# Rotary swaps in halves and a new job order for a hand-scheduled attention and expert kernel

## The chip, the cores and the metric

One Trainium2 (trn2) chip, one core. The metric is the time of one execution on the device, in microseconds (us). Lower is better.

## The reference, cut to what matters

The input is 4 sequences of 1024 tokens with 128 channels. It is normalised, and two branches read the result: a causal attention with squared scores and a decay, and a mixture of 7 experts with 2 chosen per token and one shared expert. Both are added to the input.

```python
q, k = _rope(q), _rope(k)            # 16 query heads, 8 key heads of 64, T = 1024
s = jnp.einsum('bthd,bshd->bhts', q, k) * scale
logits = 2 * jnp.log(jnp.abs(s) + 1e-30) + log_G[:, :, :, None] - log_G[:, :, None, :]
a = jnp.exp(where(mask, logits, -inf) - m)          # m = max over s
y = jnp.einsum('bhts,bshd->bthd', a, v) / (sum(a) + 1e-6)
y = (y - mean(y)) / jnp.sqrt(var(y) + 1e-9) * ln_w
out = x + y.reshape(B, T, 1024) @ w_proj + experts(xn)
```

`_rope` multiplies a head by cosines and adds its partner half, multiplied by sines. The kernel lays the 64 channels of a head out as two halves of 32 partitions, so that the partner half lies 32 partitions away. No engine is asked to move data across partitions for it: four DMAs swap neighbouring groups of 32 partitions.

## The kernel before

All is float32. After a set-up (norms, routing, shared expert) the main loop runs over 32 *pairs* p = 0..31 of query heads; two pairs in a row share their keys (index u = p // 2). A pair has 10 score steps k = 0..9, so s = 10p + k. PE (TensorE) takes the steps two at a time. A *batch* on PE is: two score steps (`scores`, L713), then the side jobs of the batch (`side`, L521 for products, L516 for transposes), then the value products of the two steps before (`values`, L742). The text numbers batches within a pair b0, b4, b8, b12, b16, by the clock of the tables, in which a pair is 20 ticks long.

The ten steps of a pair are four windows of queries in the order m = 0, 2, 1, 3. The first step of each window (k = 0, 1, 4, 6) holds the diagonal: DVE scales it by the decay ("scale", L1271), ACT squares it (L884). The others ACT squares straight out of PSUM (L888). DVE keeps a running maximum ("top", L1287 to L1304). `values` collects two windows in PSUM bank 4, and ACT must copy that bank away ("nt", L899) before PE may begin the next two windows. So values of step 4, in b12, wait for nt 0 of the pair, and nt 0 can start only when values of step 3, in b8, are done.

Around it run these jobs:

- **q and k**: PE projects a half of 512 tokens into a PSUM bank; ACT copies it to RAWq or RAWk (L822, L827); SP swaps partitions into SWPq or SWPk (L432, 4 DMAs); DVE multiplies the PSUM bank by cosines into Qt or Kt (L1249, L1258) and so frees the bank; POOL multiplies the swapped copy by sines (L1407) and adds (L1410). For keys SP then copies the two head halves crosswise ("keys", L450). Score step 0 needs half 0 of Qt, score step 1 needs half 1, and both need the keys.
- **rows**: when the maximum of a window is complete, SP copies it to G (L461, 4 DMAs). "fold" on DVE (L1313, L1315) needs all four windows and makes F; PE transposes F ("max", L516) in b4 of the next pair.
- **y, sum, n1, ysq, var, root, n2, fin, wp**: the layernorm of the outputs and the projection. n1 (L1475) and n2 (L1479) run on POOL, ysq (L907) on ACT, sum, var and three steps of root (L1322 to L1347) on DVE. ysq stands ahead of nt 0 on ACT.
- **row**: SP loads the decays of the next pair (L407) after its last decay of this pair; ACT makes four decay tiles (L812), POOL masks them ("select", L1429).
- **xe, up, down, weights, combine**: one expert at each of the pairs 8, 10, 14, 16, 20, 22, 26, whose "up" jobs are done from b16 of the next pair to b12 of the pair after that. **scatter** (L1439) writes tokens to the experts' lists on POOL, one every 2.5 ticks up to tick 145, in the first seven pairs.

Nothing is scheduled at run time. Each engine has a table (`PE_AT`, `ACT_AT`, `DVE_AT`, `POOL_AT`, `SP_AT`) of (tick, job, index), and `agenda` sorts the jobs of all pairs by 20p + tick. The ticks matter only by the order that they give on their own engine, and, on PE, by the batch. A negative tick belongs to a pair ahead of its own. PSUM banks are given out by `bank_plan`, the longest unused first, and a job waits for what last read its bank.

Of the kernel before, what the change touches and what calls it, by code (L numbers as in the profile page):

```python
# [53 lines left out]
              ("q", 232.63, 8.35, 0, 2, 1)]  # L54
PE_AT = [(26.84, "max", 0), (19.37, "y", 0), (25.37, "y", 1), (44.39, "fin", 0), (45.84, "fin", 1), (51.07, "wp", 0),
# [3 lines left out]
ACT_AT = [(9.22, "nt", 0), (18.95, "nt", 1), (-1.16, "square", 0), (-0.5, "square", 1), (0.26, "square", 2),  # L59
          (0.64, "square", 3), (5.62, "square", 4), (6.52, "square", 5), (10.9, "square", 6), (10.92, "square", 7),  # L60
          (13.7, "square", 8), (14.72, "square", 9), (-8.44, "decay", 0), (-3.62, "decay", 1), (-1.59, "decay", 2),
          (4.39, "decay", 3), (15.28, "y", 0), (21.16, "y", 1), (41.25, "fin", 0), (44.11, "fin", 1),
          (28.33, "ysq", 0), (22.18, "xe", 0), (38.52, "up", 0), (41.25, "up", 1), (44.35, "up", 2),
          (47.45, "up", 3), (58.29, "down", 0), (-30.98, "k", 0), (-21.3, "k", 1), (-23.2, "q", 0), (-15.7, "q", 1),
          (-6.79, "v", 0), (-2.92, "v", 1)]
DVE_AT = [(27.09, "fold", 0), (28.83, "max", 0), (1.62, "scale", 0), (2.35, "scale", 1), (10.29, "scale", 4),
          (13.78, "scale", 6), (6.3, "top", 0), (8.43, "top", 2), (12.46, "top", 3), (12.75, "top", 5),
          (19.39, "top", 7), (19.46, "top", 8), (19.66, "top", 9), (52.68, "wp", 0), (53.61, "wp", 1),
          (30.02, "sum", 0), (33.97, "var", 0), (39.15, "root", 0), (40.05, "root", 1), (40.62, "root", 2),
          (52.66, "up", 4), (54.46, "up", 5), (55.33, "up", 6), (57.54, "up", 7), (-21.64, "k", 0), (-15.59, "k", 1),  # L70
          (-20.02, "q", 0), (-9.81, "q", 1)]
POOL_AT = [(63.88, "combine", 0), (66.94, "combine", 1), (79.58, "combine", 2), (-0.91, "select", 0),
           (3.1, "select", 1), (7.46, "select", 2), (13.97, "select", 3), (0.29, "vs", 1), (3.55, "vs", 2),
           (13.59, "vs", 3), (33.51, "n1", 0), (44.18, "n2", 0), (-9.55, "k", 0), (-9.47, "k", 1), (-5.06, "q", 0),
           (-0.68, "q", 1)]
# [111 lines left out]
def block_program(nc, x, w_qkv, w_gate, wvT, w_proj, ln_w2, ln_g, ln_b, wr, w1, w3, w2, w1s, w3s, w2s, const,  # L187
                  out):
    f32, u32, i32 = mybir.dt.float32, mybir.dt.uint32, mybir.dt.int32
    ACT = mybir.ActivationFunctionType  # L190
    AX = mybir.AxisListType.X
    v, s, te, g, sy = nc.vector, nc.scalar, nc.tensor, nc.gpsimd, nc.sync
# [6 lines left out]
    with ctx:  # L199
# [3 lines left out]
        def sem(name):  # L203
            return ctx.enter_context(nc.semaphore(name))
# [39 lines left out]
        take = carve(0)  # L244
        RAWq, SWPq, RAWk = (take(1024) for _ in range(3))
        take = carve(5120)
        SWPk = take(1024)
        take = carve(6912)
# [38 lines left out]
        s_x = [sem(f"s_x{i}") for i in range(4)]  # L287
        s_k = sem("s_k")
        s_sq, s_sk = sem("s_sq"), sem("s_sk")
        s_g = [sem(f"s_g{i}") for i in range(2)]  # L290
# [78 lines left out]
        def _(eng):  # L369
# [75 lines left out]
            def copy_keys(u):  # L445
# [18 lines left out]
            def place(kind, u, i):  # L464
                if kind == "swapq":
                    swap_q(u)
                elif kind == "swapk":
                    swap_k(u)
                elif kind == "keys":
                    copy_keys(u)  # L470
                elif kind == "row":
# [23 lines left out]
            sp.wait_ge(s_sc, 16 * 64)  # L495
            sp.wait_ge(s_k, 32 * 16)

        @block.tensor
        def _(eng):
# [200 lines left out]
            def scores(s):  # L700
# [56 lines left out]
        def _(eng):  # L757
# [625 lines left out]
        def _(eng):  # L1383
# [161 lines left out]
```

## Time and profile before

| | |
|---|---|
| time, median of 3 runs | 1058.96 us (1055.02 to 1059.46) |
| time of the profiled execution | 1058.96 us, span 1056.9 us |
| PE busy | 994.3 us, 94% of the span |
| DVE busy | 874.1 us, 83% |
| ACT busy | 670.4 us, 63% |
| POOL busy | 606.8 us, 57% |
| mean granted TensorE clock | 0.985 |

The profile names an instruction by engine and line of the kernel (L713 is line 713), and for each group says how long its engine stood idle before it and what released it. SPq lines are DMA issues by SP. A PE busy time includes the time in which a pipelined matmul is merely in flight.

### The profile page before, as it was taken

The numbers are of one execution on the slowest core, as the hardware profiler recorded it, in microseconds if no ns is written. First come the engines' busy times: TensorE is split into PE (matmuls) and PEld (weight loads), VectorE is DVE, ScalarE is ACT, GpSimd is POOL, SyncE is SP. The second block draws the span as 40 slices with busy tenths as digits, with TensorE's granted clock in tenths as the row PEclk, the third lists the DMA queues.
The fourth block names the chain that finished last, engine by engine and source line by source line (L and its number), as shares of the span: only waits on it lengthen the run. The fifth ranks groups of instructions, "written<-read, shape, count | busy, mean of one in ns | idle before, by whom it ended". The sixth has DMA issues, their size and how long they took to land.

```text
span 1056.9 us, 23328 instructions
## 1 busy us (share of the span) xinstructions
PE 994.3 (94%) x8871; PEld 684.2 (65%) x8871; DVE 874.1 (83%) x1730; ACT 670.4 (63%) x1077; POOL 606.8 (57%) x593
## 2 busy tenths in 40 slices
PE   4999989999998999999999999999999999999884
PEld 2675565666665767676767676767676676767563
DVE  5678748898989998988998879898888899889972
ACT  1342445766666677777677868676878766776551
POOL 0311538888897565565756374756475666557421
PEclk9999999999999999999999999999999999999896
DMA  9301214443433353543544353545253335445530
GB/s 259 95 2 46 55 52 110 109 98 96 104 101 97 99 147 83 134 98 83 123 123 119 98 136 83 121 107 139 71 129 89 88 98 138 101 91 126 137 106 21
DMA packets 77951, 108.65 MB, mean 103 GB/s; under 512 B 15853, under 2 KB 46445, under 8 KB 77712
## 3 DMA queue, kind: packets, MB, share of 16 engines
q1 hardware_dynamic: 72768, 104.50, 38.8%
q0 software_dynamic: 5072, 2.67, 1.9%
q8 instruction: 70, 1.15, 0.5%
q14 instruction: 41, 0.34, 0.1%
HBM read 31.61 MB, written 11.36 MB: 41 GB/s over the span
## 4 chain that ended last, share of the span: by engine, by line
PE 74%; DVE 11%; POOL 4%; DMA 4%; issue 3%; ACT 2%; SPq 2%; POOLq 0%; DVEq 0%; ACTq 0%
PE PS L713 20%; PE PS L521 19%; PE PS L742 18%; PE PS L516 6%; PE PS L564 2%; PE PS L567 2%; PE PS L574 2%; DVE PS L1304 2%; DMA U<-H_d 2%; POOL U L1407 1%; SPq L461 1%; POOL xe_d L1439 1%; POOL Kt L1410 1%; DVE U L1271 1%; PE PS L537 1%
## 5 line engine op out<-in xcount | busy, mean ns | idle before, releaser
L713 PE MATMUL PS<-Qt,Kt 64*128 64x256 f32 (+1 forms) x2560 | 295.4, 370 | 8.1 <-DVE U L1271 7.1
L713 PEld LDWEIGHTS PS<-Qt,Kt 64*128 64x128 f32 x2560 | 219.6, 187 | 81.4 <-issue 51.7
L742 PE MATMUL PS<-U 128*64 128x256 f32 (+1 forms) x1792 | 191.6, 354 | 11.4 <-ACT U L899 11.4
L888 ACT ACTIVATE U<-PS 128x1024 f32<-128x1024 f32 x192 | 188.2, 1016 | 11.1 <-PE PS L713 8.1
L884 ACT ACTIVATE U<-U 128x768 f32<-128x768 f32 x128 | 107.7, 841 | 113.1 <-DVE U L1271 112.9
L742 PEld LDWEIGHTS PS<-U 128*64 128x64 f32 x1792 | 121.6, 138 | 87.6 <-issue 32.1
L1407 POOL TENSOR_TENSOR U<-U,consts 128x512 f32<-128x512 f32 x96 | 125.1, 1303 | 88.7 <-DMA U<-U 88.7
L1304 DVE SCALAR_TENSOR_TENSOR PS<-U,ES,PS 128x512 f32<-128x512 f32 x192 | 144.8, 754 | 17.7 <-ACT U L888 8.7
L1271 DVE SCALAR_TENSOR_TENSOR U<-PS,U 128x768 f32<-128x768 f32 x128 | 119.5, 953 | 42.6 <-PE PS L713 35.5
L1429 POOL TENSOR_SCALAR_AFFINE_SELECT U<-U 128x256 f32<-128x256 f32 x128 | 70.0, 547 | 105.4 <-ACT U L812 104.8
L1475 POOL TENSOR_TENSOR U<-U,SM 128x1024 f32<-128x1024 f32 x32 | 61.0, 1906 | 77.6 <-DVE SM L1324 77.5
L812 ACT ACTIVATE U<-U,negG 128x256 f32<-128x256 f32 (+1 forms) x256 | 102.5, 456 | 4.7 <-DMA U<-H_d 4.5
L521 PE MATMUL PS<-XT,W 128*64 128x512 f32 x384 | 104.3, 623 | 0.5 <-ACT U L835 0.5
L742 PE MATMUL PS<-U,VS 128*64 128x256 f32 x768 | 95.1, 383 | 0.0
L1479 POOL TENSOR_TENSOR U<-U,SM 128x1024 f32<-128x1024 f32 x32 | 64.9, 2029 | 47.6 <-DVE SM L1347 47.5
L1297 DVE SCALAR_TENSOR_TENSOR PS<-U,ES 128x512 f32<-128x512 f32 x96 | 83.6, 871 | 7.5 <-ACT U L888 7.0
L516 PE MATMUL PS<-consts,U 128*128 128x128 f32 x533 | 75.9, 287 | 14.1 <-POOL U L1479 13.2
L1410 POOL TENSOR_TENSOR Qt<-Qt,U 128x512 f32<-128x512 f32 x64 | 83.6, 1307 | 9.2
L516 PEld LDWEIGHTS PS<-consts,U 128*128 128x128 f32 x533 | 58.9, 144 | 37.1 <-issue 20.2
L1439 POOL DMA_INDIRECT xe_d<-U,idx_s x64 | 68.1, 1065 | 24.6 <-issue 13.0
L1304 DVE SCALAR_TENSOR_TENSOR U<-U,ES,PS 128x512 f32<-128x512 f32 x96 | 71.8, 748 | 3.4
L742 PEld LDWEIGHTS PS<-U,VS 128*64 128x64 f32 x768 | 53.1, 138 | 29.3 <-issue 8.9
(163 smaller groups left out, 1542.1 us busy)
## 6 DMA issues: line engine op xcount, KB each, us to landing
G<-U SPq DMA_DIRECT2D x512, 64.0 KB
U<-U SPq DMA_DIRECT2D x192, 128.0 KB, 2.4
U<-H_d SPq DMA_DIRECT2D x32, 512.0 KB
Kt<-Kt SPq DMA_DIRECT2D x32, 256.0 KB, 3.8
U<-in_w SPq DMA_DIRECT2D x21, 256.0 KB
acc<-in_x SPq DMA_DIRECT2D x4, 512.0 KB, 5.6
ye_d<-G SPq DMA_DIRECT2D x4, 512.0 KB, 8.3
U<-ye_d SPq DMA_DIRECT2D x4, 512.0 KB, 5.2
```

What stands on the lines that cost most here:

```text
L516: return te.transpose(to, src, ident)
L521: mm = te.matmul(to[lo:lo + 64], weights[:, lo:lo + 64], moving, start=start, stop=stop)
L713: mm = te.matmul(bank[:, 256 * n:256 * n + 256 - lo], Kt[u % 2][(ki + hd) % 2][rows, 128 * j:128 * j + 128], Qt[p % 2][m // 2][rows, 256 * ...
L742: mm = te.matmul(P[4][64 * hd:64 * hd + 64, c + lo:c + 256], vt, A[s % NA][:, o:o + 256 - lo], start=i == 0 and n == 0, stop=i == m and n ...
L812: ex = s.activation(D[un % 3][:, lo:hi], HR[:, 256 * m + 128 * k2:256 * m + 256], ACT.Exp, scale=0.5, bias=negG[:, n:n + 1])
L884: s.activation(a_, a_, ACT.Square).then_inc(a_sq, 1)
L888: s.activation(A[n % NA], PS[:, first:first + 1024], ACT.Square, scale=0.125, bias=GUARD).then_inc(a_sq, 1)
L1271: v.scalar_tensor_tensor(A[s % NA].rearrange("p (a t) -> p a t", a=2)[:, :, 0:384], PS[:, first:first + 1024].rearrange("p (a t) -> p a t" ...
L1297: v.scalar_tensor_tensor(PRUN, a_[:, :, 0], es, diag[:, :, 0], ALU.mult, ALU.max).then_inc(v_mx, 1)
L1304: v.scalar_tensor_tensor(run if i == m and n == 1 else PRUN, a_[:, :, n], es, PRUN, ALU.mult, ALU.max).then_inc(v_mx, 1)
L1407: g.tensor_tensor(sw, sw, sinT[:, cols], ALU.mult).then_inc(made, 1)
L1410: g.tensor_tensor(to, to, sw, ALU.add).then_inc(added, 1)
```

## The change

Four things. (1) Swaps go by halves of 512 tokens: queries have two RAW and two SWP buffers, one for each half; keys have one RAWk and one SWPk of half the size, so that half 1 of the keys can't be copied by ACT before half 0 has been swapped, nor be swapped before POOL has read half 0. (2) The key copies go by halves. (3) `SP_FIRST` and `SP_AT` hold the halves. (4) Every table has new ticks. Of these only the order counts; for one pair it is:

```
PE side jobs   before                                    after
 b0            k1 (odd p)                                q0
 b4            fin0 y1 fin1 (xe) max q1 (up1 up2)        fin0 fin1 (xe) y1 max (up4)
 b8            wp0 wp1 (odd p) (up3 up4)                 q1 wp0 wp1 (odd p) (up5 up6)
 b12           k0 (even p) or v0 (odd p) (up5 up6 up7)   (up7)
 b16           y0 q0 (up0) (down) v1 (odd p)             y0, v0 v1 (odd p) or k0 (down) k1 (even p) (up0 up1)
 b0 of next    -                                         (up2 up3)
ACT  before: sq4 sq5 ysq k0 nt0 sq6 sq7 decay0 sq8 sq9 y0 decay1 q0 decay2 k1 sq0 nt1 sq1 sq2 sq3 y1 fin0 fin1 q1 decay3
     after:  sq4 q1 sq5 ysq nt0 decay0 decay1 sq6 sq7 sq8 sq9 k0 y0 decay2 k1 sq0 q0 sq1 nt1 sq2 sq3 fin0 fin1 y1 decay3
DVE  before: scale4 top3 wp0 top5 wp1 scale6 var k0 root0 top7 top8 top9 q0 root1 root2 scale0 scale1 k1 top0 fold top2 max sum q1
     after:  scale4 top3 q1 wp0 top5 wp1 scale6 var root0 root1 root2 top7 top8 k0 top9 scale0 scale1 k1 top0 q0 fold top2 max sum
POOL before: select2 k0 k1 n1 vs3 select3 q0 select0 q1 vs1 select1 vs2 n2
     after:  k0 select2 vs1 vs2 n1 select3 vs3 k1 q0 select0 select1 n2 q1
SP   before: rows0 swapq row rows1 (weights) rows2 rows3 swapk, keys in b0 of the next pair
     after:  rows0 row swapq0 keys0 swapq1 rows1 keys1 swapk0 rows2 (weights) rows3 swapk1
```

(Jobs in brackets are those of an expert. On SP `swapk` belongs to even pairs, `keys` to odd ones.)

The diff, with the tables cut to the lines that the text speaks of:

```diff
-PE_AT = [(26.84, "max", 0), (19.37, "y", 0), (25.37, "y", 1), (44.39, "fin", 0), (45.84, "fin", 1), (51.07, "wp", 0),
...
-         (51.42, "up", 4), (52.75, "up", 5), (53.06, "up", 6), (55.3, "up", 7), (56.39, "down", 0), (-27.32, "k", 0),
-         (-19.7, "k", 1), (-23.89, "q", 0), (-15.09, "q", 1), (-5.46, "v", 0), (-0.43, "v", 1)]
...
+PE_AT = [(27.84, "max", 0), (18.79, "y", 0), (27.82, "y", 1), (44.03, "fin", 0), (45.99, "fin", 1), (51.86, "wp", 0),
...
+         (46.45, "up", 4), (51.42, "up", 5), (51.49, "up", 6), (54.21, "up", 7), (59.38, "down", 0), (-21.6, "k", 0),
+         (-20.01, "k", 1), (-18.69, "q", 0), (-10.08, "q", 1), (-3.38, "v", 0), (-1.77, "v", 1)]
+ACT_AT = [(10.35, "nt", 0), (24.36, "nt", 1), (1.58, "square", 0), (3.05, "square", 1), (4.9, "square", 2),
...
+          (44.82, "up", 3), (56.51, "down", 0), (-26.56, "k", 0), (-23.06, "k", 1), (-17.14, "q", 0),
+          (-12.65, "q", 1), (-1.75, "v", 0), (-0.93, "v", 1)]
...
+          (28.95, "sum", 0), (33.92, "var", 0), (33.94, "root", 0), (34.88, "root", 1), (35.35, "root", 2),
...
+           (12.49, "vs", 3), (31.25, "n1", 0), (39.16, "n2", 0), (-15.15, "k", 0), (-7.39, "k", 1), (-6.68, "q", 0),
+           (-0.83, "q", 1)]
-SP_FIRST = [("row", 0), ("swapk", 0), ("swapq", 0), ("keys", 0)]
...
+SP_FIRST = [("row", 0), ("swapk", 0), ("swapq", 0), ("swapk", 1), ("keys", 0), ("swapq", 1), ("keys", 1)]
+SP_AT = [(0.87, "rows", 0), (6.46, "rows", 1), (11.7, "rows", 2), (14.25, "rows", 3), (-33.04, "swapk", 0),
+         (-25.04, "swapk", 1), (-17.39, "swapq", 0), (-13.57, "swapq", 1), (-15.54, "keys", 0), (-11.88, "keys", 1),
+         (-17.46, "row", 0), (12.25, "weights", 0), (21.13, "weights", 1)]
...
-            def swap_q(p):
-                sp.wait_ge(a_rq, 2 * p + 2)
-                sp.wait_ge(g_q, 2 * p)
-                swap(SWPq, RAWq, s_sq)
-
-            def swap_k(u):
-                sp.wait_ge(p_wpe, 2)
-                sp.wait_ge(a_rk, 2 * u + 2)
-                sp.wait_ge(g_k, 2 * u)
-                swap(SWPk, RAWk, s_sk)
+            def swap_q(p, half):
+                sp.wait_ge(a_rq, 2 * p + half + 1)
+                if p:
+                    sp.wait_ge(g_q, 2 * p + half - 1)
+                swap(SWPq[half], RAWq[half], s_sq[half])
+
+            def swap_k(u, half):
+                sp.wait_ge(a_rk, 2 * u + half + 1)
+                sp.wait_ge(g_k, 2 * u + half)
+                swap(SWPk, RAWk, s_sk)
...
+            def copy_keys(u, half):
+
+                cols = slice(512 * half, 512 * half + 512)
                 lo, hi = slice(0, 64), slice(64, 128)
                 k0, k1 = Kt[u % 2]
-                sp.wait_ge(g_k, 2 * u + 2)
...
+                sp.wait_ge(g_k, 2 * u + half + 1)
+                sy.dma_start(k1[hi, cols], k0[lo, cols]).then_inc(s_k[half], 16)
+                sy.dma_start(k1[lo, cols], k0[hi, cols]).then_inc(s_k[half], 16)
...
-                    ac.wait_ge(s_sk, 64 * u)
-                    s.activation(RAWk[:, 512 * half:512 * half + 512], P[BANK[job]][:, :], ACT.Copy).then_inc(a_rk, 1)
+                    ac.wait_ge(s_sk, 64 * (2 * u + half))
+                    s.activation(RAWk, P[BANK[job]][:, :], ACT.Copy).then_inc(a_rk, 1)
```

## Rows read from the trace of the kernel before

**Rows 1.** Windows: PE, PEld, DVE, ACT, POOL busy, clock, DMA share, GB/s.

```profile
250.00:350.00 100.00, 93.80 (x873) 64.09 (x874) 92.07 (x155) 63.05 (x103) 85.58 (x83) 1.00 0.43 105
550.00:650.00 100.00, 99.98 (x972) 69.81 (x970) 85.28 (x154) 73.67 (x119) 58.60 (x56) 1.00 0.43 106
```

**Rows 2.** Waits of PE in the whole span: total, times, longest.

```profile
PE PS L742 <- ACT U L899: 11.4, 9, 2.0
...
PE PS L516 <- DVE F L1315: 4.0, 7, 1.6
...
PE PS L713 <- DVE Qt L1249: 1.0, 2, 0.5
```

**Rows 3.** Timeline from b8 of pair 8: start, duration, engine, [idle before].

```profile
367.56 1.79 PE L713 MATMUL PS<-Qt,Kt 64*128 64x256 f32 x16
...
373.37 0.95 DVE L1271 SCALAR_TENSOR_TENSOR U<-PS,U 128x768 f32<-128x768 f32 x1
...
374.00 0.60 ACT L827 ACTIVATE U<-PS 128x512 f32<-128x512 f32 x1 [1.66 <-PE PS L521]
...
375.14 1.73 PE L742 MATMUL PS<-U 128*64 128x256 f32 x16 [1.19 <-ACT U L899]
...
376.81 2.00 PE L713 MATMUL PS<-Qt,Kt 64*128 64x256 f32 x16
...
377.86 1.28 POOL L1407 TENSOR_TENSOR U<-U,consts 128x512 f32<-128x512 f32 x1
...
379.28 1.28 POOL L1410 TENSOR_TENSOR Qt<-Qt,U 128x512 f32<-128x512 f32 x1
...
379.32 1.08 PE L521 MATMUL PS<-XT,W 128*64 128x512 f32 x4
...
380.23 0.82 PE L742 MATMUL PS<-U 128*64 128x256 f32 x8
...
381.84 1.58 PE L713 MATMUL PS<-Qt,Kt 64*128 64x256 f32 x16
...
385.11 2.41 SPq L432 DMA_DIRECT2D U<-U  x4
...
386.96 1.22 DVE L1313 TENSOR_TENSOR G<-G 128x1024 f32<-128x1024 f32 x1
...
388.22 0.69 DVE L1315 TENSOR_TENSOR F<-G 128x512 f32<-128x512 f32 x1
...
389.71 0.60 PE L516 MATMUL PS<-consts,F 128*128 128x128 f32 x4
```

**Rows 4.** Timeline of PE: b12 of pair 1.

```profile
187.29 3.25 PE L742 MATMUL PS<-U 128*64 128x256 f32 x16 [1.97 <-ACT U L899]
```

**Rows 5.** Timeline of DVE and POOL in pair 31: scale6, root, n2.

```profile
1018.65 0.96 DVE L1271 SCALAR_TENSOR_TENSOR U<-PS,U 128x768 f32<-128x768 f32 x1 [1.25 <-PE PS L713]
...
1021.68 0.76 DVE L1297 SCALAR_TENSOR_TENSOR PS<-U,ES 128x512 f32<-128x512 f32 x1
...
1026.93 0.17 DVE L1343 TENSOR_TENSOR SM<-SM 128x16 f32<-128x16 f32 x1
...
1028.23 1.90 POOL L1479 TENSOR_TENSOR U<-U,SM 128x1024 f32<-128x1024 f32 x1 [13.61 <-DVE SM L1347]
```

**Rows 6.** DMA issues by SP, and the last row copy in the chain.

```profile
U<-U SPq DMA_DIRECT2D x192, 128.0 KB, 2.4
...
U<-xe_d SPq DMA_DIRECT2D x7, 195.0 KB, 4.4
...
1028.86 2.03 DMA G<-U
```

**Rows 7.** The windows' columns over one odd pair, pair 3 to 4.

```profile
228.00:257.00 29.00, 27.64 (x285) 19.94 (x284) 25.36 (x43) 17.50 (x30) 26.68 (x26) 1.00 0.39 96
```

**Rows 8.** Timeline of PE: start of the loop, and its longest wait there.

```profile
143.26 1.58 PE L713 MATMUL PS<-Qt,Kt 64*128 64x256 f32 x16
...
993.98 2.08 PE L713 MATMUL PS<-Qt,Kt 64*128 64x256 f32 x8 [4.27 <-DVE U L1271]
```

More of the change, by code:

```diff
@@ L54 @@
               ("q", 232.63, 8.35, 0, 2, 1)]
-PE_AT = [(26.84, "max", 0), (19.37, "y", 0), (25.37, "y", 1), (44.39, "fin", 0), (45.84, "fin", 1), (51.07, "wp", 0),
[3 rows of a table removed]
[L59 to L75, printed above, removed]
+PE_AT = [(27.84, "max", 0), (18.79, "y", 0), (27.82, "y", 1), (44.03, "fin", 0), (45.99, "fin", 1), (51.86, "wp", 0),
[3 rows of a table added]
+ACT_AT = [(10.35, "nt", 0), (24.36, "nt", 1), (1.58, "square", 0), (3.05, "square", 1), (4.9, "square", 2),
+          (4.97, "square", 3), (6.64, "square", 4), (9.5, "square", 5), (11.39, "square", 6), (11.75, "square", 7),
+          (12.69, "square", 8), (13.26, "square", 9), (-8.9, "decay", 0), (-8.85, "decay", 1), (-3.56, "decay", 2),
+          (6.22, "decay", 3), (14.87, "y", 0), (25.8, "y", 1), (45.33, "fin", 0), (45.48, "fin", 1),
[3 rows of a table added]
@@ new lines @@
+DVE_AT = [(26.09, "fold", 0), (26.65, "max", 0), (-0.54, "scale", 0), (1.3, "scale", 1), (10.31, "scale", 4),
+          (12.98, "scale", 6), (2.74, "top", 0), (6.41, "top", 2), (11.21, "top", 3), (11.85, "top", 5),
+          (15.64, "top", 7), (16.01, "top", 8), (17.4, "top", 9), (51.81, "wp", 0), (52.04, "wp", 1),
+          (28.95, "sum", 0), (33.92, "var", 0), (33.94, "root", 0), (34.88, "root", 1), (35.35, "root", 2),
+          (47.64, "up", 4), (51.84, "up", 5), (53.97, "up", 6), (54.03, "up", 7), (-22.75, "k", 0), (-18.43, "k", 1),
+          (-15.66, "q", 0), (-8.74, "q", 1)]
@@ L244, in block_program @@
         take = carve(0)
-        RAWq, SWPq, RAWk = (take(1024) for _ in range(3))
-        take = carve(5120)
-        SWPk = take(1024)
+        RAWq, SWPq = ([take(512) for _ in range(2)] for _ in range(2))
+        RAWk, SWPk = take(512), take(512)
         take = carve(6912)
@@ L287, in block_program @@
         s_x = [sem(f"s_x{i}") for i in range(4)]
-        s_k = sem("s_k")
-        s_sq, s_sk = sem("s_sq"), sem("s_sk")
+        s_k = [sem(f"s_k{i}") for i in range(2)]
+        s_sq = [sem(f"s_sq{i}") for i in range(2)]
+        s_sk = sem("s_sk")
         s_g = [sem(f"s_g{i}") for i in range(2)]
@@ L465, in place @@
                 if kind == "swapq":
-                    swap_q(u)
+                    swap_q(u, i)
                 elif kind == "swapk":
-                    swap_k(u)
+                    swap_k(u, i)
                 elif kind == "keys":
-                    copy_keys(u)
+                    copy_keys(u, i)
                 elif kind == "row":
@@ L495, in _ @@
             sp.wait_ge(s_sc, 16 * 64)
-            sp.wait_ge(s_k, 32 * 16)
+            sp.wait_ge(s_k[0], 32 * 16)
+            sp.wait_ge(s_k[1], 32 * 16)
         @block.tensor
@@ L820, in side @@
                     ac.wait_ge(p_q, 2 * p + half + 1)
-                    ac.wait_ge(s_sq, 64 * p)
-                    s.activation(RAWq[:, 512 * half:512 * half + 512], P[BANK[job]][:, :], ACT.Copy).then_inc(a_rq, 1)
+                    ac.wait_ge(s_sq[half], 64 * p)
+                    s.activation(RAWq[half], P[BANK[job]][:, :], ACT.Copy).then_inc(a_rq, 1)
                 elif kind == "k":
@@ L1401, in rotate @@
                 if kind == "q":
-                    to, sw, made, added, cosine = Qt[u % 2][half][:, :], SWPq[:, cols], g_mq, g_q, v_q
-                    po.wait_ge(s_sq, 64 * (u + 1))
-                else:
-                    to, sw, made, added, cosine = Kt[u % 2][0][:, cols], SWPk[:, cols], g_mk, g_k, v_k
-                    po.wait_ge(s_sk, 64 * (u + 1))
+                    to, sw, made, added, cosine = Qt[u % 2][half][:, :], SWPq[half], g_mq, g_q, v_q
+                    po.wait_ge(s_sq[half], 64 * (u + 1))
+                else:
+                    to, sw, made, added, cosine = Kt[u % 2][0][:, cols], SWPk, g_mk, g_k, v_k
+                    po.wait_ge(s_sk, 64 * (n + 1))
                 g.tensor_tensor(sw, sw, sinT[:, cols], ALU.mult).then_inc(made, 1)
```

10 lines of the change are left out of this document (4 added, 6 removed), and 3 rows, old and new, of tables (ACT_AT, PE_AT).

## The prediction, made before the change was run

> **What bounds the kernel now.** I read the windows first. In the middle of the run PE is busy for 99.98 of 100 us while DVE has 85.28 [rows 1]: PE is the bound, its work isn't changed by one matmul, and a new order can't gain there. In the stretch from 250 to 350 us PE has 93.80. So the second view was the list of PE's waits [rows 2]: 11.4 us in nine waits of `values` (L742) for ACT's copy nt (L899), 4.0 us of the "max" transposes for F, 1.0 us for Qt. The third was the timeline around one such wait [rows 3]. Since PE rarely idles, what has to be found is which of its waits go and which come; all times below are offsets from PE's start of b8 in pair 8, 367.56 (t8).
>
> **What it removes.** In b12 of an even pair ACT has k0 ahead of nt 0. The k0 product is the last side job before `values`, so ACT stands idle for 1.66 us, copies k0 at 374.00, and nt, 0.60 us later, sets PE free: it starts at 375.14 after 1.19 us of nothing [rows 3]. After the change k0 is in b16, and nt follows ysq directly: nt needs `values` of b8, over when b12 starts at 371.16, and ysq, which ACT can run beside the scores of b12, so nt ends near 373 and is not waited for, or for some tenths. Eight of the nine waits are of this kind; the ninth, in b12 of pair 1, is 1.97 us and leaves PE at the lower clock, for its 16 matmuls take 3.25 us there and 1.73 in pair 8 [rows 3, 4]. It came from POOL, where k0 and k1 stood ahead of n1; now only k0 does. Together: 11.4 + 1.5 = **-12.9 us**. Bounds: 0 (another job holds nt up in the same way) to -12.9; I take the whole, because the k0 copy alone was in the way.
>
> **What it adds, first: half 1 of Qt.** On POOL n2 now stands ahead of q1, and n2 needs root 2. In an even pair: q1 on ACT puts square 5, and so top 5 and scale 6, off by 0.5 us against 373.37, to t8 + 6.3 [rows 3]. From scale 6 to the end of root 0 it is 1021.68 - 1018.65 = 3.0 us, roots 1 and 2 take 1028.23 - 1026.93 = 1.3 us more, n2 takes 1.90 [rows 5], and q1 from the start of L1407 to the end of L1410 380.56 - 377.86 = 2.7 us [rows 3]. That is t8 + 15.2 to 15.4. PE reaches score step 1 of the next pair at 381.84 - 367.56 = 14.3, less the removed 1.2, plus one product more in this stretch (0.9, from 379.32 to 380.23), plus half of the 1.58 us of two steps: t8 + 14.8 [rows 3]. Wait: about 0.55 us in each even pair whose b16 holds no expert work, eight of them: **+4.4**. Bounds: 0 if DVE is half a microsecond earlier, and 1.5 each if ACT's copies hold scale 6 up for another microsecond. In odd pairs wp gives DVE and POOL more than 3 us of slack, so nothing.
>
> **Second: F.** In even pairs `swapk0` stands on SP ahead of rows2, (weights) and rows3. It waits for ACT's copy of k0: PE starts b16 at t8 + 8.1 (376.81 less 1.19; q1 has come in and k0 gone out), the k product ends 380.40 - 376.81 = 3.6 later, and a copy takes 0.6: t8 + 12.3. Then four issues for swapk0, 2.41 us, four for rows2, and four for rows3, which lands 2.03 us after its last issue starts [rows 3, 6]: 12.3 + 7.2 - 0.6 + 2.0 = 21.0. Fold and F take 1.22 and 0.69 [rows 3], so F is there at 22.95. PE would be at the max transposes at 14.8 - 0.8 + 0.55 + (389.71 - 381.84) = 22.4 in pair 8, 22.05 in a pair without xe [rows 3]. Wait: 0.95 us in pairs 0, 2, 4, 6. In pairs 8, 14, 20, 26 three weight issues (about 1.6 us) lie between as well, so that F comes at 24.6, and xe lands 4.4 us after its issue [rows 6], at 22.7, against 21.6 on PE; together 2.2 us. Sum 4 x 0.95 + 4 x 2.2 = **+12.6**. What now stands in rows 2 for F and Qt, 5.0 us, is replaced by this: **-5.0**. Bounds of the pair of terms: -5.0 (SP is free in time: k0 copied 1 to 2 us earlier) to +20 (each delay of SP a microsecond longer). Without SP's block DVE itself would reach fold near 20, which is early enough.
>
> The swap of half a tile doesn't pay in SP's time: a swap is four issues of 2.41 us whatever its width, and two pairs now need 28 of them where there were 14. In this trace a 128 KB piece lands after 2.4 us and a 64 KB row copy after 2.03 [rows 6]. The Trainium skill, "DMA: Bandwidth & Descriptors", section "Anatomy of one DMA — SWDGE (gpsimd) path", puts about 2.0 us of a DMA down as a fixed cost, independent of size; the trace agrees, and it speaks against halving. By that rule a half is 0.15 us faster than a whole, by these rows 0.4; neither changes a term above, because the waits come from order.
>
> **Third: POOL in the first seven pairs.** With the scatters POOL is busy for 26.68 of 29 us over an odd pair [rows 7]; the rest, 2.3 us, is 0.3 us ahead of each of its eight scatters, which are issued as DMAs, so it has nothing left. Before, n2 lay behind q1; now q1 to q1 is POOL's whole work of the pair, 29 us against the 27.6 in which PE is busy: up to 1.4 us for each of three odd pairs. Bounds 0 (slack of the even pair is carried over) to 1.4; I take 0.9: **+2.7**.
>
> **Fourth: the end.** Roots 1 and 2 (1.3 us [rows 5]) now come ahead of the last tops, rows3, fold and sum in pair 31, all in the chain that ends last: **+1.3**. In pair 30 DVE adds the experts' result; PE waits 4.27 us there and then runs at the lower clock, 2.08 us for 8 matmuls [rows 8]. Two of these adds move behind scale 6, but roots and n2 then hold up q1 of pair 31. Between -2 and +5; I take **+1.0**.
>
> **What costs nothing.** Set-up: k1 now waits until swapk0 has landed and swapk1 stands behind swapq0, but PE begins its loop at 143.26 [rows 8], after work that isn't moved; from ACT's copy of q0 on I count for POOL 6.5 us of SP and landing, k1 (2.7), six scatters (1.3 each), q0 and q1 (2.7 each), some 22 us, about what is there. If it isn't, each microsecond costs one. ACT's copy of k1 waits for the landed swap for 2 to 3 us in b16; behind it stands square 0 of the next pair, whose scale is no earlier; if that cover went it would cost 1 us in eight pairs. Expert pairs: PE has the down or up products besides in b16, which cover the Qt and F waits; ACT loads its silu table once per expert instead of twice, off the path.
>
> **Sum.** -12.9 + 4.4 + 12.6 - 5.0 + 2.7 + 1.3 + 1.0 = +4.1 us on the profiled execution's 1058.96, which is the median too: **1063 us**.
>
> **Rivals.** *A, the new waits don't form.* The halves are there early, nt is free, and SP or DVE are a microsecond earlier than I put them: -12.9 - 5.0 + 5.0 from the third and fourth part = -13 at the full, about -10 with some tenths left: 1049. For it: every new wait is below 2.3 us, the error of such offsets. Against it: SP really stands before rows2, by the table. It decides from 1 us less between b16 and rows3. *B, the waits add up.* SP blocks at swapk0 or swapk1 (which waits for POOL's k0) longer than its four issues; `row` and rows0 then come late too, decays hold up squares on ACT, and PE falls to its lower clock after a wait of some 2 us, as in pair 1 (1.5 us more each time): eight even pairs with 2 us more, +16: 1079, and half of it 1071. *C, nothing moves.* Each 1.19 us is handed on to the next wait and no more, and POOL's total sets the first seven pairs, before and after: 1059.
>
> **Chances.** My sum 0.42, A 0.25, B 0.18, C 0.15. A difference under 0.5% (5.3 us, 1053.7 to 1064.3) can hardly be told from none. My sum, whose own range is 1052 to 1070, puts 0.04 below that band, 0.20 in it and 0.18 above; A 0.20 below and 0.05 in it; C 0.13 in it and 0.02 above; B is above. Faster 0.24, same 0.38, slower 0.38. The range 1048 to 1073 holds the sum's range, most of A and half of B.
>
> **What the profile after would show.** Right: L742 <- ACT L899 near zero in place of 11.4; L516 <- DVE F of some 12 us with DVE L1313 waiting for DMA G<-U; L713 waiting for POOL's L1410 with about 0.5 us in even pairs; PE still full from 400 to 650 outside pairs 14 and 20; SP's L461 directly behind L432 in even pairs. Wrong: PE waits of L742 that stay; F early; a wait for k1's bank; a lower clock in the middle; or a set-up that ends after 143.3.

## The result, and the profile after

The changed kernel takes 1091.18 us (median of 4 runs, 1084.32 to 1093.35), the kernel before 1058.75 us beside it (4 runs, 1055.02 to 1059.46). The ratio is 1.0303, 95% interval 1.025 to 1.0356: 32 us slower, where 4 were forecast and 1073 was the upper end. The profiled execution took 1095.8 us. The lines named here lie 1 to 4 further down in the changed kernel: L432 is L433, L461 L463, L516 L519, L713 L717, L742 L746, L827 L831, L1313 L1317, L1315 L1319, L1410 L1414, L1479 L1483.

The page, busy time of each engine and its share of the span, then the two windows of [rows 1]:

```profile
PE 1004.8 (92%) x8871; PEld 689.6 (63%) x8871; DVE 861.8 (79%) x1730; ACT 658.7 (60%) x1063; POOL 618.1 (57%) x593
```

```profile
250.00:350.00 100.00, 90.62 (x762) 60.06 (x764) 86.20 (x139) 60.42 (x98) 78.22 (x76) 0.93 0.34 86
550.00:650.00 100.00, 94.76 (x892) 65.03 (x894) 78.87 (x142) 66.44 (x109) 58.43 (x56) 0.98 0.45 115
```

PE lost the middle too: 94.76 us in place of 99.98 from 550 to 650 (the same stretch of time, not quite of the same pairs). Its busy time rose from 994.3 to 1004.8 us for the same work, as the granted clock fell from 0.985 to 0.972, and it idled 88.9 us of the span (1093.7 - 1004.8) for 62.6. The waits, total, times and longest, beside [rows 2]:

```profile
PE PS L717 <- POOL Qt L1414: 27.3, 17, 4.8
PE PS L519 <- DVE F L1319: 18.9, 10, 5.9
...
PE PS L519 <- DMA U<-xe_d: 1.7, 2, 1.1
```

The 11.4 us of `values` on nt are gone without a rest. The 1.0 us for Qt became 27.3, the 4.0 us for F 18.9. ACT and DVE have new waits of their own, which is where the halves and the new SP order show:

```profile
ACT U L831 <- DMA U<-U: 34.7, 16, 3.1
```

```profile
DVE G L1317 <- DMA G<-U: 38.1, 24, 3.9
```

The timeline of pair 8 once more, as [rows 3]; t8 is now 376.55:

```profile
376.55 1.79 PE L717 MATMUL PS<-Qt,Kt 64*128 64x256 f32 x16
...
387.27 0.76 DVE L1301 SCALAR_TENSOR_TENSOR PS<-U,ES 128x512 f32<-128x512 f32 x1
...
387.44 2.34 POOL L1483 TENSOR_TENSOR U<-U,SM 128x1024 f32<-128x1024 f32 x1 [2.00 <-DVE SM L1351]
...
391.16 1.27 POOL L1414 TENSOR_TENSOR Qt<-Qt,U 128x512 f32<-128x512 f32 x1
...
392.48 0.92 PE L717 MATMUL PS<-Qt,Kt 64*128 64x256 f32 x8 [1.27 <-POOL Qt L1414]
...
388.65 2.41 SPq L433 DMA_DIRECT2D U<-U  x4
391.10 2.49 SPq L463 DMA_DIRECT2D G<-U  x4
...
395.24 2.42 SPq L463 DMA_DIRECT2D G<-U  x4
...
400.20 1.23 DVE L1317 TENSOR_TENSOR G<-G 128x1024 f32<-128x1024 f32 x1 [3.69 <-DMA G<-U]
...
402.30 0.63 PE L519 MATMUL PS<-consts,F 128*128 128x128 f32 x4 [2.18 <-DVE F L1319]
```

Here the reader sees both chains of the prediction. n2 waits for the root (2.00), q1 stands behind n2, PE behind q1 (1.27). k's swap stands on SP ahead of the third and fourth gather, DVE stands 3.69 us ahead of fold, PE 2.18 us ahead of the max transposes. Not every wait is of such a pair. All eight pairs that the prediction named for Qt have one, 15.5 us together; the other nine, 11.8 us, are in pairs 1, 3 and 5 (5.1), 30 (4.8) and five others (0.4 each). Of the eight pairs named for F five have one, 7.4 us together; 5.7 us are in pairs 5, 10, 16 and 22, and 5.85 at the very end, in pair 31, where PE stood 3.28 us for n2 before.

Where the 37 us between the two profiled spans arise, by the starts of the F transposes (one for each pair, 176.04 and 1032.99 the first and the last before, 171.29 and 1069.90 after): the first comes 4.8 us earlier, the eight pairs from it take 17.3 us more, the next sixteen 16.4, the six after these 6.8, the rest 1.1.

### The profile page after: what moved, and what is told of

It reads as the page before. It is cut to its first block, busy times and chain, and to the rows that moved or that the text cites. A ratio compares the mean times of both kernels' runs of the same rounds, so it can differ in the third digit from the quotient of the medians.

```text
span 1093.7 us, 23641 instructions
## 1 busy us (share of the span) xinstructions
PE 1004.8 (92%) x8871; PEld 689.6 (63%) x8871; DVE 861.8 (79%) x1730; ACT 658.7 (60%) x1063; POOL 618.1 (57%) x593
## 3 DMA queue, kind: packets, MB, share of 16 engines
q8 instruction: 70, 1.15, 0.5%
## 4 chain that ended last, share of the span: by engine, by line
PE 61%; DVE 12%; POOL 8%; SPq 7%; DMA 5%; issue 3%; ACT 2%; POOLq 0%; DVEq 0%; ACTq 0%
PE PS L524 16%; PE PS L717 16%; PE PS L746 14%; PE PS L519 5%; SPq L463 4%; DMA G<-U 3%; PE PS L577 3%; PE PS L567 3%; PE PS L570 3%; DVE PS L1308 2%; POOL U L1411 2%; POOL U L1483 2%; POOL xe_d L1443 1%; DVE G L1317 1%; POOL Qt L1414 1%
## 5 line engine op out<-in xcount | busy, mean ns | idle before, releaser
L717 PE MATMUL PS<-Qt,Kt 64*128 64x256 f32 (+1 forms) x2560 | 303.6, 375 | 35.4 <-POOL Qt L1414 27.3
L717 PEld LDWEIGHTS PS<-Qt,Kt 64*128 64x128 f32 x2560 | 223.2, 189 | 112.4 <-issue 53.9
L746 PE MATMUL PS<-U 128*64 128x256 f32 (+1 forms) x1792 | 192.8, 355 | 0.0
L1411 POOL TENSOR_TENSOR U<-U,consts 128x512 f32<-128x512 f32 x96 | 123.2, 1283 | 109.1 <-DMA U<-U 109.0
L746 PEld LDWEIGHTS PS<-U 128*64 128x64 f32 x1792 | 120.1, 138 | 75.6 <-issue 36.4
L1479 POOL TENSOR_TENSOR U<-U,SM 128x1024 f32<-128x1024 f32 x32 | 61.2, 1911 | 187.7 <-DVE SM L1328 187.6
L1483 POOL TENSOR_TENSOR U<-U,SM 128x1024 f32<-128x1024 f32 x32 | 71.9, 2247 | 77.2 <-DVE SM L1351 77.2
L816 ACT ACTIVATE U<-U,negG 128x256 f32<-128x256 f32 (+1 forms) x256 | 99.3, 456 | 5.5 <-DMA U<-H_d 5.4
L746 PE MATMUL PS<-U,VS 128*64 128x256 f32 x768 | 96.4, 388 | 0.0
L1301 DVE SCALAR_TENSOR_TENSOR PS<-U,ES 128x512 f32<-128x512 f32 x96 | 81.6, 850 | 18.6 <-ACT U L892 16.9
L1414 POOL TENSOR_TENSOR Qt<-Qt,U 128x512 f32<-128x512 f32 x64 | 82.1, 1283 | 9.2
L519 PE MATMUL PS<-consts,U 128*128 128x128 f32 x533 | 75.0, 283 | 12.7 <-POOL U L1483 9.9
L746 PEld LDWEIGHTS PS<-U,VS 128*64 128x64 f32 x768 | 55.8, 142 | 39.8 <-issue 21.8
L519 PEld LDWEIGHTS PS<-consts,U 128*128 128x128 f32 x533 | 57.9, 142 | 36.1 <-issue 20.2
L1317 DVE TENSOR_TENSOR G<-G 128x1024 f32<-128x1024 f32 x32 | 40.4, 1263 | 38.1 <-DMA G<-U 38.1
```

Source lines behind the costliest of these rows:

```text
L519: return te.transpose(to, src, ident)
L717: mm = te.matmul(bank[:, 256 * n:256 * n + 256 - lo], Kt[u % 2][(ki + hd) % 2][rows, 128 * j:128 * j + 128], Qt[p % 2][m // 2][rows, 256 * ...
L746: mm = te.matmul(P[4][64 * hd:64 * hd + 64, c + lo:c + 256], vt, A[s % NA][:, o:o + 256 - lo], start=i == 0 and n == 0, stop=i == m and n ...
L816: ex = s.activation(D[un % 3][:, lo:hi], HR[:, 256 * m + 128 * k2:256 * m + 256], ACT.Exp, scale=0.5, bias=negG[:, n:n + 1])
L1483: g.tensor_tensor(y3, y3, bc(sgg[p % 2], 2, 64), ALU.mult).then_inc(g_n2, 1)
```

## The experiments

Each kernel was timed beside the kernel before (whose median was 1057.2 to 1058.3 us each time). The first four change one or two places in an order.

**n2 behind q1 again.**

```diff
-(39.16, "n2", 0)
+(39.2, "n2", 0)
```

> The changed kernel with one place changed: POOL's n2 goes behind q1 again, so that q's second half no longer waits 2.3 us behind a normalisation that itself waits for DVE's root. Order theory (the two in-order queues of POOL and SP make the new waits): the score's waits for Qt fall from 27.3 us to 12 to 15 us, F's waits stay near 19 us, and the time falls from 1091 to 1074 to 1082 us, the granted clock rising with it. Structure theory (half-size swaps and one buffer for k make the new waits, whatever the order): n2 only changes place with a half that comes as late as before, the Qt waits stay above 20 us, and the time stays at 1087 to 1094 us.

1097.15 us, ratio 1.0354 (1.0312 to 1.0397): no gain at all. Both theories fail. The Qt waits did fall, but others came, and DVE's busy time went from 861.8 to 909.4 us with the same instructions. Waits of PE, then DVE's group of the root's products (count | busy, mean ns), in this kernel and in the changed one:

```profile
PE PS L519 <- DVE F L1319: 22.6, 18, 5.9
PE PS L717 <- DVE Kt L1262: 18.7, 7, 3.7
...
PE PS L717 <- POOL Qt L1414: 5.2, 3, 2.9
```

```profile
L1347 DVE TENSOR_TENSOR SM<-SM 128x16 f32<-128x16 f32 x96 | 41.2, 429 | 1.9
```

```profile
L1347 DVE TENSOR_TENSOR SM<-SM 128x16 f32<-128x16 f32 x96 | 18.7, 195 | 1.9
```

The timeline of DVE and POOL in pair 3 of this kernel shows how 195 ns become 429:

```profile
245.58 1.88 DVE L1349 TENSOR_TENSOR SM<-SM 128x16 f32<-128x16 f32 x1
...
247.70 1.17 DVE L1347 TENSOR_TENSOR SM<-SM 128x16 f32<-128x16 f32 x1
...
245.39 0.79 POOL L1433 TENSOR_SCALAR_AFFINE_SELECT U<-U 128x256 f32<-128x256 f32 x2
246.15 1.27 POOL L1411 TENSOR_TENSOR U<-U,consts 128x512 f32<-128x512 f32 x1
247.56 1.28 POOL L1414 TENSOR_TENSOR Qt<-Qt,U 128x512 f32<-128x512 f32 x1
```

A 128x16 instruction of 0.17 us ends at 247.46 and the next but one at 248.87, each with POOL's instruction (247.42, 248.84). With n2 first, POOL itself waits for the root, and that kept the two apart.

**k's first swap behind the third gather and the weights, and both moves.**

```diff
-(-33.04, "swapk", 0)
+(-27.7, "swapk", 0)
```

> The changed kernel with one place changed: SyncE issues k's first swap behind the third row gather and the weights, ahead of the fourth gather, instead of ahead of all three. Order theory: the folds' waits for gathered rows fall (38.1 us on DVE to under 25 us), the waits on the row maximum F fall from 18.9 us to 8 to 12 us, Qt's waits stay, and the time falls to 1078 to 1085 us. Structure theory: what the rows gain the swap loses, as ScalarE stands longer at k's second half for the single buffer to come free (34.7 us in 16 waits now, over 50 us then), and the time stays at 1088 to 1100 us.

1073.98 us, ratio 1.0164 (1.0147 to 1.0181): 17 us of the 32 come back from one place in SP's queue. Page and waits of this kernel:

```profile
PE 994.5 (93%) x8871; PEld 685.6 (64%) x8871; DVE 868.1 (81%) x1730; ACT 657.4 (61%) x1063; POOL 629.4 (59%) x593
```

```profile
PE PS L717 <- POOL Qt L1414: 29.3, 17, 4.8
...
PE PS L519 <- DVE F L1319: 7.9, 6, 5.9
```

F's waits fell by 11.0 us, of the 7.9 left 5.85 are the last pair's. PE's busy time fell by 10.3 us at the same time: the clock of this execution is back at 0.980. So between the two profiled spans (1093.7 and 1069.0) idle time gave 14.4 us and busy time 10.3. The gain doesn't hang on that clock: in the other executions it was 0.974 and 0.975 here (1073 to 1076 us) and 0.974 to 0.979 in the changed kernel (1084 to 1093 us). The sixteen pairs from the ninth on now take 1.7 us more than before, and not 16.4; the first eight still take 10.2 more, and in them PE waits 17.9 us for Qt, for 1.0 before.

> Both moves together. Order theory: the two gains add up: 1060 to 1070 us, Qt's waits 12 to 15 us, F's 8 to 12 us. Structure theory: 1085 us or more. Clock theory beside both (each wait of TensorE of over about 2 us in the rows is followed by matmuls at the lower clock, so that a few waits cost more than their length): the granted clock rises from 0.972 to 0.98 or more, and the busy time of PE falls by 5 us or more beside the waits.

1092.93 us, ratio 1.0333 (1.0313 to 1.0353), DVE busy 915.2 us. The clock is 0.975 and PE busy 1003.6 us, so the clock theory's signs fail as well. Its premise is not safe either: in the changed kernel the granted clock was 1.00 in the 2 us behind PE's wait of 2.18 us at 402.30, and 0.50 behind one of 1.70 us at 576.04 (which had another, of 1.10 us, 2.7 us ahead of it). Beside the run above, timed together with it, n2 behind q1 costs 19 us. No theory had this.

**nt ahead of k0, in the kernel before.**

```diff
-ACT_AT = [(9.22, "nt", 0),
+ACT_AT = [(9.0, "nt", 0),
```

> The kernel before with one place changed: ScalarE's copy of the normalised inputs (nt, first) goes ahead of k's first copy. My sum put the wait of the values on nt at 11.4 us in nine waits, at which TensorE stands, and the prediction counted its end as the gain of the change. If that term was sized rightly: 1047 to 1053 us, the wait of the values on nt gone. If the time is given back by the next wait instead (k's first copy later, then the swap and the keys), 1057 to 1061 us, with waits of the score on Kt in place of those on nt.

1054.64 us, ratio 0.9978 (0.9967 to 0.9988). The waits of PE:

```profile
PE PS L713 <- DVE U L1271: 10.0, 8, 4.6
PE PS L516 <- DVE F L1315: 7.1, 10, 1.6
PE PS L742 <- ACT U L899: 2.7, 1, 2.7
```

Of 11.4 us 8.7 are gone, and the waits for the scaled scores (7.1 before) and for F (4.0) took 6.0 of them. The time gained 2.6 us by the medians, between the two cases expected, and the waits on Kt that the second foresaw did not come. My term for this step was 12.9; the ninth wait, in pair 1, is not touched by this run (it is the 2.7 that is left).

**The order alone, with whole swaps.** The tables of the changed kernel (SP: k's swap at -25.04, q's at -13.57, keys at -11.88), the buffers and copies of the one before.

> The new order of PE, ScalarE, DVE and POOL with the old buffers: whole swaps for q and k and one whole copy of the keys, as in the kernel before, on SyncE behind the fourth gather (k's swap), behind q's second half (q's swap) and then the keys. It tells the order from the halving. If the order alone makes the loss: 1075 to 1095 us, with Qt's waits of 25 us or more. If the halved swaps with their single buffer for k make it: 1055 to 1065 us.

1132.74 us, ratio 1.0707 (1.0689 to 1.0726), Qt's waits 54.9 us in 20. So the loss needs no halves: with whole swaps it is larger than the 1075 to 1095 us of that case, and the changed kernel is 42 us faster. The two differ in SP's order too. A whole swap of k needs both of ACT's copies and so stands behind all four gathers here; a run below has the halves at that place as well. No run has the halves in the order before, so what they do there is not known.

**Two buffers for k.** `RAWk` and `SWPk` become pairs, and ACT's copy of k1 waits for its own half's buffer.

```diff
-        RAWk, SWPk = take(512), take(512)
+        RAWk = [take(512) for _ in range(2)]
+        take = carve(5120)
+        SWPk = [take(512) for _ in range(2)]
```

> The changed kernel with k's first swap behind the third gather and the weights (1074 us measured for that alone) and two half-size buffers for k's raw and swapped values instead of one, so that ScalarE's second copy of k no longer waits for the first half's swap to land (44.7 us in 16 waits). Order theory: those waits go, and the time stays within 3 us of 1074, as Qt's waits (29.3 us) hang on POOL's order. Structure theory: ScalarE's freed 45 us show on the path, Qt's waits fall below 20 us, and the time falls to 1060 to 1067 us.

1072.60 us, ratio 1.0142 (1.0119 to 1.0165), Qt's waits 28.3 us. ACT's 44.7 us at k1 are gone and nothing else moves: with that order they lie off the path.

**k's first swap one place further back.** First with the single buffer (-25.7 in place of -27.7, behind all four gathers), then with two.

> The changed kernel with k's first swap behind all four gathers (instead of behind three, 1074 us). If the gathers' place is all that counts, the last fold's landing comes earlier too and the time falls by 1 to 4 us, to 1070 to 1073 us, with DVE's wait for gathered rows below 16.1 us. If k's first half is now late (ScalarE's copy of the second half waited 44.7 us on its swap, in the kernel with three gathers ahead), the score waits on Kt, and the time rises to 1076 to 1082 us.

1151.85 us, ratio 1.0881 (1.0858 to 1.0905), 19 us above the run with whole swaps at that place. Neither expectation saw the size: the second named the side and 1076 to 1082 us. One place behind the best is a cliff: the fourth gather comes late, k0's swap behind it, and ACT stands at k1 with q's copies and the squares of the next pair queued behind:

```profile
415.59 0.60 ACT L831 ACTIVATE U<-PS 128x512 f32<-128x512 f32 x1 [10.25 <-DMA U<-U]
```

> The kernel with k's first swap behind all four gathers (1152 us, ScalarE waiting 137.8 us in 16 times at k's second copy until the first half's swap has landed) with two half-size buffers for k's raw and swapped values instead of one. If the single buffer makes that cliff (ScalarE stands at k's second copy, and everything queued behind it there with it): the 137.8 us go, and the time falls to 1070 to 1080 us. If k's first half is itself late for the keys and the score: the score or the transposes wait on k just the same, and the time stays above 1130 us.

1108.98 us, ratio 1.0477 (1.0438 to 1.0517): between both. The single buffer makes 43 us of the cliff, the place of k's swap itself the other 36 over the 1073 with three gathers ahead. PE's waits are for Qt here (in the kernels with two buffers the lines lie 4 further down again), and 4.2 us for Kt:

```profile
PE PS L721 <- POOL Qt L1418: 42.2, 21, 5.1
```

**The root behind q1.** The kernel with both moves, its root put behind the maxima top 7 to 9 (the "small sums" of the expectation):

```diff
-(33.94, "root", 0), (34.88, "root", 1), (35.35, "root", 2)
+(37.41, "root", 0), (37.42, "root", 1), (37.43, "root", 2)
```

> The kernel with both moves (1093 us; POOL works on q's second half while DVE works on the root's 128x16 instructions, and these took 429 ns instead of 195) with DVE's root put behind the small sums of the same pair, some 5 us later, when POOL is done with q. If two engines in each other's way are what made the move of n2 a loss: DVE's busy time falls from 915 to 875 us or less, L1347 takes under 230 ns on average again, and the time falls by 10 us or more, to 1065 to 1080 us. If instead n2's delay was the loss (the normalised values come late for who waits for them): the root and n2 come later still, and the time stays at 1090 us or rises.

1076.59 us, ratio 1.0183 (1.0152 to 1.0213): 16 us less, as the first case has it. DVE's groups:

```profile
L1301 DVE SCALAR_TENSOR_TENSOR PS<-U,ES 128x512 f32<-128x512 f32 x96 | 99.4, 1035 | 22.6 <-ACT U L892 19.8 <-DMA G<-U 2.3 <-issue 0.3
...
L1347 DVE TENSOR_TENSOR SM<-SM 128x16 f32<-128x16 f32 x96 | 16.8, 175 | 2.2
```

The root is free, but DVE's busy time is 898.1 us and not under 875: the first step of a maximum (L1301, 81.6 us in the changed kernel) now often runs beside POOL's q, at 1035 ns. That n2 came late was not the loss: it now starts 10.1 us after the variance on average, for 6.2 with both moves. But the move also takes the root from ahead of the maxima that fold waits for (PE's waits for F fell from 16.7 to 8.8 us), and the run doesn't tell this from the two engines standing in each other's way. That they are the loss is shown for DVE's time, and argued for the 16 us.

**The scatters behind q1.** In the kernel of 1074 us the two scatters that stand ahead of n2 and q1 in the first seven pairs go behind them.

```diff
-SCATTER_AT = [5 * c / 2 for c in range(64 - EARLY)]
+SCATTER_AT = [5 * c / 2 + max(0, 19.2 - 5 * c / 2 % 20) * (5 * c / 2 % 20 > 14) for c in range(64 - EARLY)]
```

> The changed kernel with k's first swap behind the third gather and the weights (1074 us; Qt's waits 29.3 us in 17), and in POOL's queue the two scatters that stand ahead of n2 and of q's second half in each of the first seven pairs put behind them. In that kernel n2 began 1.5 to 1.9 us after the root's last instruction in these pairs (271.81 for 270.35), as POOL came to it only then. If the scatters ahead of it make q late: Qt's waits fall by 8 to 12 us, to under 21 us, and the time to 1062 to 1068 us. If q's landing or its projection is late (PE or SyncE), nothing moves: 1072 to 1076 us.

1073.39 us, ratio 1.0144 (1.0113 to 1.0175). Qt's waits fell by 8.6 us as expected, and the time didn't:

```profile
PE PS L717 <- POOL Qt L1414: 20.7, 16, 3.7
...
PE PS L519 <- DVE F L1319: 12.2, 6, 5.9
```

F's waits rose by 4.3 us, and PE's busy time from 994.5 to 999.9 us. A wait taken away in one place came back in the next, as in the run of nt.

**Root and n2 in the kernel before, one at a time and together.** n2 to 39.29 (ahead of q1), the root to 34.02, 34.03, 34.04 (unbroken behind var).

> The kernel before with only POOL's n2 put ahead of q's second half, as in the changed one; this is the step that my sum priced at 4.4 us. By that term: 1061 to 1064 us, with waits of the score on POOL's Qt of some 4 us. By the cost that the undoing showed in the changed kernel (moving n2 back made it 6 to 19 us slower, since DVE's root then ran beside POOL's q): a gain, 1050 to 1056 us, with DVE's busy time below 870 us. By the whole of Qt's waits seen after (29 us): 1075 us or more.

1274.86 us, ratio 1.2051 (1.2022 to 1.2079). The timeline around one of these waits:

```profile
401.59 0.17 DVE L1345 TENSOR_TENSOR SM<-SM 128x16 f32<-128x16 f32 x1
...
402.42 0.17 DVE L1347 SCALAR_TENSOR_TENSOR SM<-SM 128x16 f32<-128x16 f32 x1
...
402.68 1.90 POOL L1479 TENSOR_TENSOR U<-U,SM 128x1024 f32<-128x1024 f32 x1 [6.49 <-DVE SM L1347]
...
407.26 1.65 PE L713 MATMUL PS<-Qt,Kt 64*128 64x256 f32 x8 [5.12 <-POOL Qt L1410]
```

```profile
PE PS L713 <- POOL Qt L1410: 151.3, 30, 7.3
```

The old root is broken up: its first step ended at 395.27, the other two stand behind the maxima and q's first half. n2 waits for them (6.49), q1 for n2, PE for q1, thirty times, 151.3 us, and at a clock of 0.919. By the letter the last case holds, 1075 us or more, but the 217 us are more than seven times the 29 that it was built on.

> The kernel before with only DVE's root put unbroken straight behind the variance, as in the changed one, n2 staying behind q's second half. If POOL's work on q delays the root's small instructions there too (in the changed kernel with n2 back, L1347 took 429 ns instead of 195): DVE's busy time rises from 874 to 890 us or more, and the time by 5 to 20 us, to 1063 to 1078 us. If an early root is only good (n2 can go sooner): 1050 to 1058 us.

1123.88 us, ratio 1.0652 (1.0601 to 1.0704), DVE busy 909.4 us. The direction is the one expected of two engines in each other's way, the size, 66 us, is three times its upper end. PE stood 11.7 us for F, and 14.0 us for DVE's own half of Qt.

> The kernel before with both: the root early and n2 ahead of q's second half. n2 ahead alone made 1275 us, as the root's last two steps stood behind q's first half on DVE and POOL waited for them with q behind. If n2's price is set by the root's place, this kernel is back near the one before: 1050 to 1068 us, with Qt's waits under 30 us. If n2 ahead is dear with whole swaps for another reason: above 1100 us.

1089.47 us, ratio 1.0297 (1.0278 to 1.0316). Above the range, but 185 us below n2 ahead alone and 34 below the root alone. It is still 32 us above the kernel before, with Qt's waits at 7.0 us and F's at 13.6 for 4.0. An early root with n2 ahead is dear in that order, and no run tells why.

> The same two edits on the fastest kernel so far (nt ahead of k's first copy and k behind the scatters in the set-up, 1052.4 us). It moves with the run before it: 5 us below that one, 1045 to 1063 us; a candidate for the fastest if the root, freed of POOL's work, is worth more than q's delay.

1089.34 us, ratio 1.0309 (1.0281 to 1.0337): no candidate, and the 5 us of the base are lost in it.

Together (medians in us; the new order is the one of 1074 us):

| | n2 behind q1 | n2 ahead of q1 |
|---|---|---|
| order before, root broken and late | 1058 | 1275 |
| order before, root early | 1124 | 1089 |
| new order, root late | 1077 | not run |
| new order, root early | 1093 | 1074 |

The same move of n2 costs 217 us, or gains 34, or 19, by where the root stands.

**k behind the first scatters, in the set-up.** The unexpected 4.8 us at the start had their own run. In the kernel before POOL's k0 and k1 ran beside DVE's routing; in the changed one they didn't. DVE in the one and in the other:

```profile
102.89 1.73 DVE L1131 TENSOR_TENSOR U<-U 128x480 f32<-128x480 f32 x1
...
104.65 1.15 DVE L1130 COPY U<-U 128x64 f32<-128x64 f32 x1
```

```profile
103.32 0.65 DVE L1135 TENSOR_TENSOR U<-U 128x480 f32<-128x480 f32 x1
...
104.01 0.20 DVE L1134 COPY U<-U 128x64 f32<-128x64 f32 x1
```

```diff
-("k", 159.29, 8.22, 0, 2, 1)
+("k", 191.0, 0.5, 0, 2, 1)
```

> The kernel before with nt ahead of k's first copy (1054.6 us) and, in the set-up, POOL's two halves of k behind the first six scatters instead of ahead of them, so that they no longer run beside DVE's routing instructions (1.73 and 1.74 us beside POOL, 0.65 and 0.62 us without it in the changed kernel). If the two engines delay each other there: the loop of TensorE starts at 139 to 141 us instead of 143.3, and the time is 1050 to 1052 us. If the set-up's end hangs on the keys instead: the start stays at 143 us or later, and the time at 1054 to 1057 us.

1052.43 us, ratio 0.9943 (0.9924 to 0.9962), with the loop's start where it was expected:

```profile
140.01 1.58 PE L713 MATMUL PS<-Qt,Kt 64*128 64x256 f32 x16
```

The kernel with nt alone started its loop at 143.8. This is the fastest kernel here, faster than both: two places in two tables of the kernel before, nt ahead of k0 on ACT and k behind the scatters on POOL.

## Why the prediction was wrong

The sign was right and the size was not: +4.1 forecast, +32 measured. The sign is little to its credit, as it gave slower and same 0.38 each. By its own steps:

- **nt, -12.9.** The wait went, all of it. The gain did not come with it: in the order before, taking eight of the nine waits away (8.7 us) was worth 2.6 us, since PE arrives 1.2 us earlier and then waits for the next thing. The prediction gave this a name, rival C, and a chance of 0.15, but let the sum take the whole. If the price holds in the new order, which no run shows, the term is wrong by some 10 us.
- **Half 1 of Qt, +4.4.** The chain was right and every link close: in pair 8 n2 began 10.9 us after t8 (10.6 forecast) and took 2.34 us for 1.90, Qt was there at 15.9 (15.2 to 15.4), and PE waited 1.27 us for 0.55. What failed is the size and the count: the eight waits priced at 4.4 us came to 15.5, above the upper bound of 12, and nine more came, 11.8 us, among them pairs 1, 3 and 5, whose slack was put at more than 3 us; 27.3 us in all. What they cost in time could not be separated: taking 8.6 us of them away returned nothing, and taking n2 away made it worse.
- **n2's place itself.** The step priced n2 ahead of q1 by how late q1 comes. The runs showed more: n2 ahead also keeps POOL's q off DVE's root. Moving it back costs 6 us in the changed kernel and 19 with SP's order mended, and no term held it. The root's own new place had a term only for the end of the run; in the order before, the early root costs 66 us with n2 behind q1 and 32 with it ahead.
- **F, +12.6 - 5.0.** The mechanism stood, on SP in the order foreseen. In pair 8 k0's swap started 12.1 us after t8 (12.3), PE waited 2.18 us (2.2, with xe). That size is in part luck: the last gather landed about 3 us after its last issue began, not 2.03, so F came at t8 + 25.6 (24.6), and PE was a microsecond later too (23.6 for 22.4). The total is luck as well: outside pair 31 F's waits are 13.1 us for 12.6, but pairs 2, 4 and 6 had none, and 10, 16 and 22, which the prediction had covered by expert work, had 4.8. What it cost was more than the waits: undone, 11.0 us of them gave back 17.
- **The clock.** But for the 1.5 us of pair 1 it was kept out of the sum, and stood in rival B with 1.5 us for each of eight pairs. Measured: PE's busy time +10.5 us in the profiled executions. B named the right thing and stopped at 1079.
- **POOL full, +2.7.** The first eight pairs took 17.3 us more; with SP's order mended 10.2, of which 7.4 are idle time of PE. The waits seen there are Qt's, 17.9 us; why they are so long in these pairs stays open. It is not the two scatters' place. They come where the scatters are, and the sixteen pairs behind, with the same order and hardly any scatters, lose 1.7 us; no run took the scatters out.
- **The end, +1.3 and +1.0.** From score step 6 of pair 31 to its F it is 13.29 us (1056.61 to 1069.90) for 12.06: +1.23, as forecast. The six pairs ahead of it cost 4.5 us with SP's order mended, not 1.0.
- **Costs nothing: the set-up.** It gained 3.6 us, PE's loop beginning at 139.64 for 143.26, and 4.8 up to the first F. The prediction looked for a loss there and never for what POOL's work did to DVE. **ACT at k1** was right: 34.7 us of waits, off the path in this order, as the two buffers showed.
- **The halves.** A half-size swap lands in 2.1 us for 2.4 [rows 6], 0.3 us less, between the two figures weighed there (the section of the Trainium skill named there is on DMAs issued by GpSimd, and these are SyncE's). That halving doesn't pay in SP's time stands: with k's first swap behind all four gathers halves with one buffer for k were 19 us slower than wholes. What they do pay for is the freedom to swap k's first half early, and in this order that was worth more (1133 us for wholes, 1074 with k0's swap at its best place).

So of the 32 us one place in SP's queue made 17. The rest, in the profiled spans of that kernel and the one before (1069.0 and 1056.9): -5.8 up to the first F, +10.2 in the first eight pairs, +1.7 in the next sixteen, +4.5 in the six after them and +1.6 at the end.

## What to carry to other kernels

In a kernel with hand-ordered in-order queues a wait that is taken away is worth little until the next one behind it is known to be slack; here 8.7 us of waits gave back 2.6 in one place and 11.0 gave back 17 in another. A job's place in a queue has no price of its own: n2's cost between +217 and -34 us, by one other job. When work of an engine that computes from SBUF is moved, look first at which instructions of the other it will run beside, and price a new wait by its length and the clock after it.

## What the runs showed of the hardware

DVE instructions that read two SBUF operands were held until POOL's tensor instruction beside them ended: 0.17 us became 1.88 and 1.17, and 0.65 became 1.73 for a 128x480 product. Some with one SBUF operand were held as well: a 128x64 copy took 1.15 us beside POOL and 0.20 without. Products with an operand in PSUM kept their time: L1262 takes 683 ns in the changed kernel and in the one with n2 back, while L1347 went from 195 to 429. POOL seems to be held in turn: n2 in pair 8 started at 387.44, while DVE's L1301 ran from 387.27 to 388.03, and took 2.34 us; 25 of the 32 n2 took that long in the changed kernel, and 25 of 32 took 1.90 before. The Trainium skill, "GPSIMD Engine Reference", section "Specifications", says that GpSimd shares its SBUF interfaces with VectorE, and that DVE instructions in a 2-port perf mode or with two SBUF inputs contend for them. The Trainium skill, "SBUF — State Buffer", section "SBUF: two separate sides", adds that whoever starts first holds the shared pair for the whole instruction. The traces agree with the first, by the ends at 247.46 and 247.42, and pair 8, where DVE had started first, fits the second. In pair 3 of the kernel with n2 back the order is another: DVE's L1349 is on record from 245.58, POOL's select before it ended at 246.18, and yet POOL's L1411, from 246.15, ran its normal 1.27 us and DVE's ended only behind it. DVE's busy time was 909 us with n2 back in the new order and 898 with the root late as well, against 862 in the changed kernel, for the same instructions.

In the profiled executions the granted clock was 0.985 before, 0.972 after, 0.980 with SP's order mended, and 0.919 in the run with 151 us of waits for Qt, where PE's busy time was 1061.3 us for the 994.3 of the kernel before.
